# Stacked context rows in the setup of a gated cross-attention and expert kernel, and loads moved ahead of the border between its stages

**Profiler page.** One profiled execution on the slowest core, in us unless ns is written; L12 is line 12 of the kernel. 1 busy time (PEld: TensorE's weight loads), 2 busy tenths in 40 slices (PEclk: granted clock), 3 DMA queues, 4 the chain that ended last, 5 costly groups with the idle time before them and its releaser, 6 DMA issues. The chain is left out here.

```text
span 2996.7 us, 47848 instructions
## 1 busy us (share of the span) xinstructions
PE 2887.4 (96%) x14607; PEld 2429.6 (81%) x14607; DVE 1851.1 (62%) x3596; ACT 1554.3 (52%) x4121; POOL 1324.6 (44%) x1266
## 2 busy tenths in 40 slices
PE   8899999999999999999983999999999999999998
PEld 7688888888888888888873888878788887878886
DVE  6576677776767766777754474554747464554733
ACT  4455555555555555555533555555555555555553
POOL 1333334333333333343323756565574656565552
PEclk9999999999999999999995999999999999999999
DMA  7311031110211112111102333332333333233322
GB/s 250 81 57 41 30 86 46 56 56 24 76 60 42 56 44 58 59 42 56 43 29 78 111 107 120 102 120 90 122 112 118 108 110 128 87 122 98 117 77 71
DMA packets 166050, 246.59 MB, mean 82 GB/s; under 512 B 37289, under 2 KB 82577, under 8 KB 165959
## 3 DMA queue, kind: packets, MB, share of 16 engines
q1 hardware_dynamic: 148551, 197.09, 20.8%
q0 software_dynamic: 17408, 48.48, 5.2%
HBM read 186.69 MB, written 60.75 MB: 83 GB/s over the span
## 5 line engine op out<-in xcount | busy, mean ns | idle before, releaser
L32 PE MATMUL psum<-wh,hT 128*128 128x512 f32 x3072 | 714.5, 390 | 0.0
L1175 POOL TENSOR_TENSOR probs<-exp_scores,inv_sums 128x512 f32<-128x512 f32 (+1 forms) x512 | 348.9, 703 | 822.0 <-PE psum L630 462.1
L32 PEld LDWEIGHTS psum<-wh,hT 128*128 128x128 f32 x3072 | 574.7, 188 | 118.5
L32 PE MATMUL psum<-xb,wa 128*128 128x512 f32 x2688 | 629.4, 391 | 24.6 <-POOL xb L1824 9.9
L32 PEld LDWEIGHTS psum<-xb,wa 128*128 128x128 f32 x2688 | 504.8, 189 | 139.1 <-ACT p_copy L1520 14.3
L824 ACT ACTIVATE exp_scores<-psum,neg_max 128x154 f32<-128x154 f32 x1024 | 383.3, 391 | 77.4 <-DVE neg_max L931 75.3
L32 PE MATMUL psum<-wo,attnT 128*128 128x512 f32 x1536 | 413.1, 404 | 1.4 <-DVE attnT L913 1.4
L32 PE MATMUL psum<-xT,wq 128*128 128x512 f32 x1536 | 383.9, 398 | 5.7 <-PEq L97 4.2
L32 PEld LDWEIGHTS psum<-xT,wq 128*128 128x128 f32 x1536 | 289.0, 189 | 75.0 <-issue 4.5
L32 PEld LDWEIGHTS psum<-wo,attnT 128*128 128x128 f32 x1536 | 270.6, 189 | 46.9 <-DVE attnT L913 1.8
L32 PE MATMUL psum<-probsT,values 128*128 128x512 f32 x1152 | 282.1, 398 | 0.2
(11 more groups left out here) (185 smaller groups left out, 4116.5 us busy)
## 6 DMA issues: line engine op xcount, KB each, us to landing
w_raw<-in_L_ffn_w_dram SPq DMA_DIRECT2D x256, 256.0 KB, 2.8
w_raw<-in_L_ffn_w_dram SPq DMA_DIRECT2D x64, 512.0 KB, 4.5
x_in<-in_x_dram SPq DMA_DIRECT2D x16, 1024.0 KB, 5.2
partial<-in_x_dram SPq DMA_DIRECT2D x64, 256.0 KB, 2.7
x_dram<-x SPq DMA_DIRECT2D x16, 1024.0 KB, 5.2
out_dram<-x SPq DMA_DIRECT2D x16, 1024.0 KB, 7.2
values_dram<-stage SPq DMA_DIRECT2D x8, 640.0 KB, 4.0
keys_dram<-stage SPq DMA_DIRECT2D x4, 1232.0 KB, 7.5
```

The source lines that it names most:

```text
L32: ins = pe.matmul(out, stationary(s), moving(m), start=first and n == 0, stop=last and n == len(PASSES) - 1, skip_group_check=added)
L1175: ins = pool.tensor_tensor(probs[:, cols].rearrange("p (h n) -> p h n", n=wide)[:, :, 0:n], exp_scores[:, u % 2, :, first:first + n], inv_ ...
```

**Old kernel.**

| what | value |
|---|---|
| median of 3 runs | 2992.26 us |
| the profiled execution's own time | 2998.44 us |
| its span in the profile | 2996.7 us |
| mean granted TensorE clock | 0.985 |
| TensorE matmul busy | 2887.4 us, 96% |
| VectorE, ScalarE, GpSimd busy | 62%, 52%, 44% |
| setup stage | 0 to 81.9 us |
| border between attention and experts: from the first slot scatter of the last group to the experts' first matmul | 1579.7 to 1628.3 us |

**Computes.**

```python
x = x + tanh(g_xattn[0]) * cross_attention(layernorm(x), ctx, Wq, Wk, Wv, Wo, bo)   # softmax over 154 rows
h = layernorm(x).reshape(T, D)                              # T = 8192
probs = softmax(h @ router_w); e = argmax(probs); gate = probs[e]
pos = place of the token among those of its expert; keep = pos < 1024
expert_in[e, pos] = h * keep
y = (gelu(expert_in @ w1) @ w2)[e, pos] * (gate * keep)
x = x + tanh(g_ffn[0]) * y
```

**Change tried.** In the setup, ctx_last holds the 26 last rows of the four batches one under the other (32 partitions a batch), not four copies of those of one batch. Its values go to a DRAM tensor of their own, lasts_dram, and the attention stage loads them from there. The steps "V" now take two batches each, and one step "L" makes all the last values. The low halves of weight pieces 6 and 8 are computed by GpSimd, the order of the steps is another, and 6 copies replace 24.

x_in, the slot table and its first indices live through the whole kernel. At the end of the attention stage the first two pieces of w1 are loaded into the place of x_in, then the slot table, and VectorE copies the first indices from it.

```diff
-    ctx_last = sb(stack, "ctx_last", [P, 2, CC, B, 4, 32], F32R)
+    ctx_last = sb(stack, "ctx_last", [P, 2, CC, B, 32], F32R)
...
+    POOL_PIECES = (6, 8)
     ORDER = (("W", 0), ("W", 1), ("K", 0), ("W", 2), ("K", 1), ("W", 3), ("W", 4), ("K", 2), ("W", 5), ("K", 3),
-             ("W", 6), ("V", 0), ("W", 7), ("V", 1), ("W", 8), ("V", 2), ("W", 9), ("V", 3))
+             ("W", 6), ("W", 7), ("V", 0), ("W", 8), ("V", 1), ("W", 9), ("L", 0))
...
+        def split_piece(n):
+            flat, w, _ = piece_views(n)
+            pool.wait_ge(raw_hi, n + 1)
+            pool.tensor_tensor(w(LO), flat, w(HI).bitcast(F32), ALU.subtract).then_inc(raw_split_pool, 1)
+
+        split_piece(6)
         pool.wait_ge(stats0_ready, 1)
         pool.tensor_tensor(rstd0[:, :], var_eps0[:, :], half_neg[:, :], ALU.pow).then_inc(rstd0_ready, 1)
+        split_piece(8)
...
                 for s in (HI, LO):
                     for c in range(CC):
                         src = ctxT[:, s, c, :].bitcast(F32).rearrange("p (b m) -> p b m", b=B)[:, :, P:M]
-                        for j in range(4):
-                            dve.tensor_copy(ctx_last[:, s, c, :, j, 0:REM], src).then_inc(last_ready, 1)
+                        dve.tensor_copy(ctx_last[:, s, c, :, 0:REM], src).then_inc(last_ready, 1)
...
-        pe.wait_ge(last_ready, 8 * CC)
-        for b in range(B):
+        for n in range(2):
             for m in range(USES):
-                half, last = m // 2, m % 2
+                b, half = 2 * n + m // 2, m % 2
...
-                pe.wait_ge(bank_lo, USES * (QUADS + b - 1) + m + 1)
+                pe.wait_ge(bank_lo, USES * (QUADS + n - 1) + m + 1)
                 for c in range(CC):
-                    rows = (lambda s: ctx_last[:, s, c, b, :, :].rearrange("p j n -> p (j n)")) if last else (
-                        lambda s: ctxT[:, s, c, M * b:M * b + P])
-                    ins = split_matmul(pe, psum[:, 4 + m, :], rows,
+                    ins = split_matmul(pe, psum[:, 4 + m, :], lambda s: ctxT[:, s, c, M * b:M * b + P],
                                        lambda s: wv[:, s, c, 512 * half:512 * (half + 1)], c == 0, c == CC - 1)
                 ins.then_inc(bank_ready, 1)
+        pe.wait_ge(last_ready, 2 * CC)
+        for m in range(2):
+            pe.wait_ge(bank_lo, USES * (step_of("L", 0) - 1) + m + 1)
+            for c in range(CC):
+                ins = split_matmul(pe, psum[:, 4 + m, :], lambda s: ctx_last[:, s, c, :, :].rearrange("p b n -> p (b n)"),
+                                   lambda s: wv[:, s, c, 512 * m:512 * (m + 1)], c == 0, c == CC - 1)
+            ins.then_inc(bank_ready, 1)
...
         sp.wait_ge(x1_stored, 32 * NG)
+        w1_v = env["w1"].rearrange("e (c p) f -> p e c f", p=P)
+        for p in range(2):
+            sp.dma_start(env["raw1"][:, p, :, :], w1_v[:, 0, :, 2 * P * p:2 * P * (p + 1)]).then_inc(env["raw1_loaded"][p], 16)
+        sp.wait_ge(slots_stored, 16 * TILES * NG)
+        sp.dma_start(env["slots"][:, :, :, :].rearrange("p e k c -> p e (k c)"),
+                     slots_dram.rearrange("(e p k) c -> p e (k c)", e=E, p=P)).then_inc(env["slots_loaded"], 16)
...
         over_groups(dve, group)
+        dve.wait_ge(env["slots_loaded"], 16)
+        dve.tensor_copy(env["index_next"][:, :], env["slots"][:, 0, :, 0]).then_inc(env["next_ready"], 1)
...
         over_groups(pool, group)
-        pool.wait_ge(slots_stored, 16 * TILES * NG)
...
-        sp.dma_start(slots[:, :, :, :].rearrange("p e k c -> p e (k c)"),
-                     slots_dram.rearrange("(e p k) c -> p e (k c)", e=E, p=P)).then_inc(slots_loaded, 16)
...
-        load_w1(0, 0)
-        load_w1(0, 1)
         for j in range(4):
             load_w2(0, j)
...
-        dve.wait_ge(slots_loaded, 16)
-        next_index(0)
         w1_sums(0, 0)
```

More of the change, by code:

```diff
@@ L62, in flamingo_block @@
     KN = 2 * 2 * M
-    VN = 2 * 4 * DH + 2 * DH
+    VN = 2 * 4 * DH
+    LN = 2 * INNER
     SCALE = float(DH) ** -0.5
@@ L74, in flamingo_block @@
     values_dram = nc.dram_tensor("values_dram", (B, QUADS, P, VN), F32, kind="Internal").ap()
+    lasts_dram = nc.dram_tensor("lasts_dram", (B, 32, LN), F32, kind="Internal").ap()
     x1_dram = nc.dram_tensor("x1_dram", (T + 1, D), F32, kind="Internal").ap()
@@ L85, in flamingo_block @@
         half_neg = sb(outer, "half_neg", [P, TILES], F32)
+        x_in = sb(outer, "x_in", [P, TILES, D], F32)
+        slots = sb(outer, "slots", [P, E, CAP // P, 2], U32)
+        index_next = sb(outer, "index_next", [P, CAP // P], U32)
+        raw1 = x_in[:, :, :].rearrange("p t d -> p (t d)").rearrange("p (r c n) -> p r c n", r=2, c=KC)
+        sem = lambda name: outer.enter_context(nc.semaphore(name))
+        slots_loaded, next_ready = sem("slots_loaded"), sem("next_ready")
+        raw1_loaded = [sem("raw1_loaded0"), sem("raw1_loaded1")]
         with ExitStack() as attention:
@@ L94, in flamingo_block @@
             token = sb(attention, "token", [P, TILES], F32)
-            x_in = sb(attention, "x_in", [P, TILES, D], F32)
             xT = sb(attention, "xT", [P, 2, KC, GN], F32R)
@@ L110, in setup_block @@
     (B, M, KC, CC, INNER, D, E, T) = [env[k] for k in ("B", "M", "KC", "CC", "INNER", "D", "E", "T")]
-    (RT, RL, ROWS, REM, PAIR, KN, VN) = [env[k] for k in ("RT", "RL", "ROWS", "REM", "PAIR", "KN", "VN")]
-    ctx_in, keys_dram, values_dram, x1_dram, slots_dram = [env[k] for k in (
-        "ctx_in", "keys_dram", "values_dram", "x1_dram", "slots_dram")]
+    (RT, RL, ROWS, REM, PAIR, KN, VN, LN) = [env[k] for k in ("RT", "RL", "ROWS", "REM", "PAIR", "KN", "VN", "LN")]
+    ctx_in, keys_dram, values_dram, lasts_dram, x1_dram, slots_dram = [env[k] for k in (
+        "ctx_in", "keys_dram", "values_dram", "lasts_dram", "x1_dram", "slots_dram")]
     x_in, xT, x_tiles = env["x_in"], env["xT"], env["x_tiles"]
@@ L120, in setup_block @@
     ctxT = sb(stack, "ctxT", [P, 2, CC, ROWS], F32R)
-    ctx_last = sb(stack, "ctx_last", [P, 2, CC, B, 4, 32], F32R)
-    STAGE = max(B * KN, QUADS * VN)
+    ctx_last = sb(stack, "ctx_last", [P, 2, CC, B, 32], F32R)
+    BV = QUADS * VN
+    STAGE = max(B * KN, 2 * BV, LN)
     stage = sb(stack, "stage", [P, 2, STAGE], F32R)
     ctx_sb = stage[:, 1, 0:(RT + 1) * CC * P].bitcast(F32).rearrange("p (t d) -> p t d", t=RT + 1)
-    empty_slots = sb(stack, "empty_slots", [P, T // P, 2], U32)
+    empty_slots = env["slots"][:, :, :, :].rearrange("p e k c -> p (e k) c")
     zero_row = sb(stack, "zero_row", [1, D], F32)
@@ L136, in setup_block @@
     raw_loaded = [sem("raw_loaded0"), sem("raw_loaded1")]
-    raw_hi, raw_split = sem("raw_hi"), sem("raw_split")
+    raw_hi, raw_split, raw_split_pool = sem("raw_hi"), sem("raw_split"), sem("raw_split_pool")
     consts_set, consts_shaped = sem("consts_set"), sem("consts_shaped")
@@ L152, in setup_block, with uses, step_of, stored_by @@
     V_PIECE = 4
+    POOL_PIECES = (6, 8)
     ORDER = (("W", 0), ("W", 1), ("K", 0), ("W", 2), ("K", 1), ("W", 3), ("W", 4), ("K", 2), ("W", 5), ("K", 3),
-             ("W", 6), ("V", 0), ("W", 7), ("V", 1), ("W", 8), ("V", 2), ("W", 9), ("V", 3))
-    assert len(pieces) == 10 and QUADS == 4 and B == 4
+             ("W", 6), ("W", 7), ("V", 0), ("W", 8), ("V", 1), ("W", 9), ("L", 0))
+    STEPS = [step for step in ORDER if step[0] != "W"]
+    assert len(pieces) == 10 and QUADS == 4 and B == 4 and B * 32 == P
     USES = 4
-    def stored_by(n):
-        return 16 * (min(n, QUADS) // 2 + 2 * (max(n - QUADS, 0) // 2))
+    def uses(what):
+        return 2 if what == "L" else USES
+    def step_of(what, n):
+        return STEPS.index((what, n))
+    def stored_by(k):
+        return sum(32 if STEPS[j][0] == "V" else 16 for j in range(k % 2, k, 2))
     def piece_views(n):
@@ L189, in _ @@
                 if n + 2 < len(pieces):
-                    sp.wait_ge(raw_split, n + 1)
+                    if n in POOL_PIECES:
+                        sp.wait_ge(raw_split_pool, POOL_PIECES.index(n) + 1)
+                    else:
+                        sp.wait_ge(raw_split, n + 1 - sum(k < n for k in POOL_PIECES))
                     load_piece(n + 2)
@@ L197, in _ @@
                              stage[:, n % 2, 0:B * KN].bitcast(F32).rearrange("p (b n) -> p b n", b=B)).then_inc(stored[n % 2], 16)
-            else:
[L199 to L203, removed]
+            elif what == "V":
+                for c in range(2):
+                    sp.wait_ge(bank_lo, USES * (QUADS + n) + 2 * c + 2)
+                    sp.dma_start(values_dram[2 * n + c].rearrange("q p n -> p q n"),
+                                 stage[:, n % 2, c * BV:(c + 1) * BV].bitcast(F32).rearrange(
+                                     "p (q n) -> p q n", q=QUADS)).then_inc(stored[n % 2], 16)
+            else:
+                sp.wait_ge(bank_lo, USES * step_of(what, n) + uses(what))
```

(72 more changed lines are left out.)

**After the run.** New time over old: 0.9957, so close to no change.

The changed kernel takes 2981.99 us, the median of 6 runs (2978.13 to 2984.40); the kernel before took 2995.26 us in the same 6 rounds (2991.22 to 2997.31). The ratio is 0.9957, with a 95% interval of 0.9945 to 0.9968. The profiled execution of the changed kernel took 2984.40 us, its span is 2982.7 us.

| stretch | before, us | after, us | difference |
|---|---|---|---|
| start to the first load of the attention stage | 81.97 | 70.26 | -11.71 |
| from there to the last store of x1 into the output | 1480.96 | 1480.10 | -0.86 |
| from there to the first slot scatter of the last group | 16.81 | 19.52 | +2.71 |
| the border: from there to the experts' first matmul | 48.56 | 43.24 | -5.32 |
| from there to the end | 1368.40 | 1369.58 | +1.18 |

What follows compares the result with a forecast made beforehand. The prediction took TensorE to bound the setup, then transfers at 316 GB/s, and w1 competing with the gathers to bound the border: 2992.3 - 8 (setup) - 3 (border) = 2981 us, range 2975 to 2987 us.

Steps and rivals of the forecast that it cites:

- 8 us won in the setup: Setup: of 13.4 us of matmuls taken off TensorE, 8 us come back, given the transfers and a possible short wait.
- 3 at the border: Border: 3 us in all, from w1 moved off the gathers' stretch (up to 3.6 us) and earlier w1 sums.
- TensorE as the limit from 42 to 76 us: Setup: TensorE is the limit from 42 to 76 us, in a stretch where it has no gap.
- 13.4 us of matmuls taken off it: Setup: 72 matmuls with ctx_last become 18, taking 54/72 of 17.8 us, 13.4 us, off TensorE.
- At 316 GB/s the setup can hardly end before 74 us: Setup: about 10.8 MB left to move at 40 us take 34 us at 316 GB/s, ending hardly before 74 us.
- The wait for the second piece of Wq: Setup: the second wq piece, ahead of the first values on ScalarE and VectorE, may cost TensorE a short wait; unsized.
- The two change places, and little is won by that: Border: the slot load goes ahead of the barrier, but the barrier then waits for it; little won.
- 1 MB of w1 that no longer competes with the gathers: Border: 1 MB of w1 moves to a stretch with DMA at 0.00, freeing up to 3.6 us at 288 GB/s.
- earlier w1 sums: Border: VectorE starts its w1 sums about 2 us earlier.

Runs made afterwards that it cites:

- setup alone: The changed kernel with slot table, first indices and w1 loaded after the attention stage again, so new setup with old border; 2990.13 us, ratio 0.9987 to the kernel before.
- border alone: The kernel before with only the new border, its old setup kept; 2994.01 us, ratio 0.9995 to the kernel before.

**Why the prediction was right, and which of its steps were not.**

The prediction said 2981 us (2975 to 2987), 8 us won in the setup and 3 at the border, and faster at 0.84. The kernel took 2982.0 us. Behind the total two of the steps failed, losses of 3 us were left out, and that the number fits to 1 us is luck in two ways. It was reckoned from 2992.3 us, the median of three runs, while the kernel before took 2995.3 us in the six that were compared: forecast was a gain of 11 us, measured one of 13.3. And in the traces the setup won 11.7 us and the border 5.3, which is 17.0 and not 11, of which other stages took 3.0 back.

**The main cause is the 54 matmuls of the setup that fell away.** The prediction had TensorE as the limit from 42 to 76 us and 13.4 us of matmuls taken off it. With these 54 matmuls put back and all else of the change kept, they cost TensorE 12.4 us, and the attention stage starts at 79.97 us, not at 70.26: 9.7 us of the 11.7 that the setup became shorter. That kernel took 2992.4 us, 0.9993 of the kernel before (0.9984 to 1.0003), against 0.9957 for the whole change. The step was right.

**"At 316 GB/s the setup can hardly end before 74 us" failed.** It took the mean rate of the stretch from 40 to 60 us, 316 GB/s at a share of 0.89, as the rate that the queues can reach, though the kernel before moved 363 GB/s at a share of 1.02 in the first half of it. When TensorE no longer held the stores back, they moved 364 GB/s between 40 and 60 us, and the stage ended at 70.3 us. With 364 in place of 316 the same sum, 10.8 MB from 40 us on, gives 29.7 us and 70 us. That it fits so closely is in part luck: the last store went alone, the rate fell to 232 GB/s in the last 2.3 us, and the mean from 40 us to the stage's end was 349. The Trainium skill, DMA: Bandwidth & Descriptors, section Specifications, gives about 358 GB/s as the limit of the memory for one core, half of the 716 of a stack; with one core at work this trace is slightly above it, at 364 in 20 us. That the transfers limit the end remains a matter of reading: ScalarE waited 1.8 us for a store before it could take out the last values.

**The wait for the second piece of Wq came as it was said, and was short**: TensorE stood still for 1.45 us. The other relief of VectorE was not priced: 6 copies into ctx_last in place of 24 take 0.8 us, not 3.0, and TensorE's first matmul of the values starts at 39.2 us, not at 42.2 (0.45 us of this is an earlier context load). GpSimd's low halves bring nothing: with them on VectorE again the stage ends at 70.2 us.

**"The two change places, and little is won by that" failed, and with it the reason for the gain at the border.** The prediction counted 3 us there and put them down to 1 MB of w1 that no longer competes with the gathers, and to earlier w1 sums. The border became 5.3 us shorter. With only w1 loaded in its old place it was 0.6 us longer than in the changed kernel; with only the slot table loaded in its old place it was 4.3 us longer. The first of these differences shows nothing, as four traces with one and the same new border spread over 43.2 to 43.95 us. Of the 5.3 us, 4.2 lie between the first scatter and the first gather (15.5 us before, 11.3 after). The other 1.1 lie behind the first gather, where the eight traces vary from 31.7 to 33.1 us wherever w1 is loaded. The wrong step was to take the changeover between the blocks as a fixed time that follows whatever is last. In the five traces in which GpSimd goes straight from its last scatter to the end of its block, the first load of the expert stage is issued 5.61 or 5.62 us after that scatter's issue ends, whatever else is done in that time. The slot load and the index copy end 1.7 us before that (1578.65 and 1580.35 us), so they cost nothing there. In the three traces in which GpSimd waits for its scatters at the end, it is 6.81 to 6.83 us, and the slot load, 2.7 to 4.0 us to its indices, and the handover to GpSimd come behind it.

**The competition with the gathers was not the limit.** GpSimd issues the eight gathers one after the other, 1.0 to 1.4 us each with 0.3 between, from 1581.17 to 1592.09 us, and its first root comes only behind the eighth, though the variance has been ready since 1589.5. These 10.9 us were 10.6 before, with w1 loaded beside them, and 11.3 with w1 put back alone. With w1 ahead VectorE's sums start right after the changeover, but VectorE then waited 1.9 us for a gathered tile.

**What the prediction left out is TensorE's clock at the end of attention.** There the router's matmuls took 3.42 and 3.58 us in the changed kernel, at a granted clock of 0.50, which is the level of 1.2 GHz, and 1.85 and 2.54 us before, at 0.84 in the mean; that is 2.6 of the 2.7 us that this stretch became longer. TensorE had been idle for 4.6 us ahead of the transposes in both. In eight traces of kernels with the same work there, the stretch took 16.5 to 16.8 us four times and 19.0 to 19.5 us four times. So it is no effect of the loads ahead of the border: with them it appears in both levels, and with the old border as well. Taken off the measured time, it would leave the kernel near 2979 us. The attention stage itself took 1477.6 to 1483.1 us in the eight traces, with the same work. Cut into stretches of 10 us from its start, the two shortest traces have one with a mean clock under 0.97 (0.85), the two longest four (0.69 to 0.83), one of them between 1540 and 1550 us, while TensorE worked on the last group.

**The other loss left out is a halt of TensorE among the experts, at full clock.** In the changed kernel it stood still once for 1.23 us between two blocks of products, with nothing to wait for that the profile shows, and the experts took 1.2 us more than before. With the new setup alone it stood still twice, for 1.19 and 1.10 us, and they took 2.6 us more. Over the eight traces the experts took 1367.5 to 1368.7 us without such a halt, 1369.4 to 1369.7 with one and 1371.0 with two, and one DMA queue, which the profile calls "instruction", moved 33, 42 and 51 packets: nine more for each halt. So the halts go with the loading of instructions; that it causes them is likely and not tried. None of the three traces with 72 matmuls of the last rows has one, all five with 18 do.

**The halves do not add up in the runs.** The setup alone was 0.9987 of the kernel before (0.9977 to 0.9996), the border alone 0.9995 (0.9985 to 1.0004), both together 0.9957. In their own stretches they do add up (11.1 and 5.3 us). What was lost elsewhere is told by the traces. The setup alone lost 2.2 us by the lower clock before the scatters and 2.6 us by the two halts among the experts. The border alone had the long stretch before the scatters (2.7 us) and a dip to 0.83 between 1540 and 1550 us, in an attention stage that was 2.1 us longer. With the 54 matmuls back the same two losses stand, 2.7 and 2.1 us, so its time does not show the border's gain either. Among the ten runs of the border alone the one at a mean clock of 0.988 took 2986.6 us, those at 0.984 took 2993.9 to 2996.3 us. The Trainium skill, TensorE: Matmul & The Clock Gate, section What's actually happening, says that the gate runs freely and does not begin anew with a kernel, so that the same kernel can meet it in another phase; the two levels in one and the same stretch agree with that. Why the halves met the lower clock in most of their runs and the whole change did not stays open: no run here told it apart.

**What to carry to other kernels.**

When a stage ends with software-issued transfers on one engine, look at how long after the last of them the next stage's first instruction comes; another engine's short load and copy fit in that time for nothing, and a wait on that engine itself makes it longer. When a limit is lifted, do not bound the rest by the DMA rate of the stretch that the limit held back, and count what stands in front of the last store. If the gain is a fraction of a per cent, compare stage by stage by milestones of the traces, and take several traces of one kernel as the measure of a small difference: here the attention stage alone varied by 5.5 us along with the dips of its clock, and the experts by up to 2.6 where TensorE halted, against a change of 13.3.

**What the runs showed that was not expected.**

- The end of a block behind a software-issued scatter: 5.61 to 5.62 us from the end of the last scatter's issue to the next block's first load in five traces, although the scatters had landed after 1.1 to 1.2 us, when the slot load was issued. With a wait for the landing in front it is 6.81 to 6.83 us in three traces. Which part of the block's end takes this time wasn't tried.
- The queues moved 364 GB/s over 20 us of setup, loads and stores mixed, at a share of 1.04.
- TensorE's halts of 1.1 to 1.4 us among the experts at full clock, with nine more packets in the instruction queue for each.
- Each of the three kernels with ten runs has a spread of 7 to 10 us among them, and the mean granted clock largely goes with it: with the 54 matmuls back, 2989.7 us at 0.988 and 2996.9 us at 0.984.
